# Gated layers of a cross-attention and feed-forward kernel: twelve contraction products placed over the steps of the local attention in another order

## The chip, the cores and the metric

One core of a Trainium2 chip runs the whole program. The metric is device time in microseconds (us) of one execution, as the median of several.

## The reference, cut to what matters

The program takes 2048 rows of 256 features through a cross-attention, a feed-forward with butterfly matrices, a second cross-attention, and two gated layers with local attention. Only the gated layers are touched. Each of the two computes:

```python
h = shift_token(x)                     # second half of the features from the row before
q, k, v = split(h @ wqkv, 3)           # 8 heads of 64
q, k = rotary_xpos(l2norm(q) * qs, l2norm(k) * ksc)
o = local_attention(q, k, v)           # windows of 128, each sees itself and the one before
x = x + o @ wo                         # called y_mid in the kernel
h = shift_token(x)
h = layernorm(h) * lg + lb
a, g = split(h @ w1 + b1, 2)           # 682 hidden each
x = x + (a * gelu(g)) @ w2 + b2        # "contraction" below is this product with w2
```

## The kernel before, in words

Each layer works through four chunks of CH = 512 rows, so there are eight chunks, numbered 0 to 7 over both layers (NCH = 4, LAYERS = 2). Two chunks are in work at a time: the attention of the front chunk f, and the feed-forward of the chunk behind it, b = f - 1. `iterations` calls `body(f, lf, b, lb)` for f = 0 (nothing behind), 1 to 7, and once more for the last feed-forward alone. Every engine runs its own in-order program of this kind, and semaphores tie them together.

One body on TensorE (PE) is: eight projections `project` (queries and keys), with `mean` of the chunk behind after the first and `variance` after the fourth; the list MIDDLE of values, expansions of the chunk behind and spreads of the inverse norms; then the local attention, a loop of SLOTS + WEIGH = 21 steps u = 0 to 20; then two `output` products (L1835).

The attention has 16 slots (4 windows times 4 pairs of heads). In step u TensorE issues, in this order:

- `scores(u)`, L1802, for u below 16;
- `weigh(u - 5)`, L1824, for u from 5 on;
- `turn(u - 3)`, L1811, four transposes, for u from 3 to 18;
- one contraction product, L1871, of the chunk behind: `contract(m, j)` adds hidden block j (HT1 = 6 blocks, the last of 42 rows) into output half m (DT = 2), so there are twelve.

Around these, VectorE (DVE) masks slot u and finds its extreme (L2073), takes the reciprocal of the sums (L2081) and copies every odd transposed slot (L2087). ScalarE (ACT) takes the exponential of slot u (L1970), then, in the step in which a window's last slot has been weighed (u = 8, 12, 16, 20), copies the window's output (`o`, L1976), and then copies every even transposed slot (L1982), which falls in odd steps. GpSimd (POOL) normalises (L2123). There is one buffer for transposed slots, so `turn(t)` waits for the copy of slot t - 1, and `weigh` of a window's first slot waits for the copy of the window before.

`finish(m)` on VectorE (L2061) adds half m of the contraction to the residual stream `y` and raises `y_done`. After its sixteen normalisations GpSimd waits for `y_done` of both halves, then runs `split_rows(f + 1)`: for each half of the features a cast (L2152) and a subtraction (L2155), which the first `project` of the next body needs. In the body of f = 3 GpSimd then splits the second layer's `wqkv` (L2145, L2147); project of chunk 4 waits for the first two of these four instructions. In the bodies of f = 0 and f = 4 it splits `w1` in the same way.

SyncE (SP) is one queue. Per body it loads the next rotary table (L1717, 1 MB), which ScalarE scales (`scale_table`, L1921) before it copies the first projection (L1934), and then moves each projected unit by four small transfers (L1728) that VectorE's `sine` (L1996) waits for. At the end of its pass for f = 4 it waits until both contraction halves of the chunk behind are full, loads the second layer's `w2` (L1702, L1703), and only then comes to the next table.

Of the kernel before, what the change touches and what calls it, by code (L numbers as in the profile page):

```python
# [15 lines left out]
DT = D // P  # L16
# [16 lines left out]
HT1 = -(-HID1 // P)  # L33
# [10 lines left out]
def hid_rows(j):  # L44

    return P if j < HT1 - 1 else LASTH
# [1512 lines left out]
WPC = CH // WIN  # L1559
SLOTS = WPC * PAIRS  # L1560
TURN, WEIGH = 3, 5
FINISH_AT = (HT1 + 1, 2 * HT1 + 1)
KW = CH + WIN
LOADED = 5 + LAYERS * 2 * 2 * 3
PARTS = [(k, term) for k in range(DT) for term in ((0, 0), (1, 0), (0, 1))]
# [14 lines left out]
def layers_phase(nc, tag, a, wqkv, y, y_mid, resid, resid_at, resid_dram, cst, ident, ones_mean, eps):  # L1580
# [4 lines left out]
    with Scope(nc, tag) as s:  # L1585
# [86 lines left out]
        def back_free(pe, c, pos):  # L1672

            if pos < 2:
                pe.wait_ge(y_done, DT * c + pos + 1)
            elif pos == 2:
                pe.wait_ge(centred, DT * (c + 1))
            elif pos == 3:
                pe.wait_ge(std_done, c + 1)
            else:  # L1680
                j, i = divmod(pos - 2 - BACK_AG, 2)
                pe.wait_ge(gated if i else gelued, HT1 * c + j + 1)
# [66 lines left out]
        def _(pe):  # L1749
            def project(c, l, j):  # L1750
                ring_free(pe, c, j)
                if j == 0:
                    pe.wait_ge(staged, 2 * DT * (c + 1))
                if j == 0 and isinstance(c, int) and c == NCH:
                    pe.wait_ge(qkv_split, 2)
                for i, (k, (w, x)) in enumerate(PARTS):
                    last = pe.matmul(ring[:, j % 2, :], wqkv[w][:, k, j * P:(j + 1) * P], y_parts[x][:, k, :],
                                     start=i == 0, stop=i == len(PARTS) - 1)
                last.then_inc(ring_full, 1)

            def norm_sums(c, half):
                pe.wait_ge(squared, UNITS * c + GROUPS * (half + 1))
                if half == 0 and not (isinstance(c, int) and c == 0):
                    pe.wait_ge(o_copied, WPC * c)
                for i in range(GROUPS):
                    last = pe.matmul(ov[GROUP * i:GROUP * (i + 1), :, :].rearrange("p m q -> p (m q)"),
                                     cst["sel"][:, GROUPS * half + i, :], sq[:, i, :], start=half == 0, stop=half == 1)
                last.then_inc(n2_part, 1)
# [69 lines left out]
            def mean(c, l):  # L1838
                pe.wait_ge(mid_done, DT * (c + 1))
                back_free(pe, c, 0)  # L1840
                for k in range(DT):
                    last = pe.matmul(back[:, 0, :], ones_mean[:, :], y_mid[:, k, toks(c, l, k)], start=k == 0, stop=k == DT - 1)
                last.then_inc(back_full, 1)

            def variance(c):
                pe.wait_ge(hsquared, c + 1)
                back_free(pe, c, 1)
                for k in range(DT):
                    last = pe.matmul(back[:, 1, :], ones_mean[:, :], gel[:, k, :], start=k == 0, stop=k == DT - 1)
                last.then_inc(back_full, 1)  # L1850
# [14 lines left out]
            def contract(c, l, m, j):  # L1865
                if j == 0:
                    back_free(pe, c, BACK_Y + m)
                    pe.wait_ge(gated, HT1 * (c + 1))
                    pe.wait_ge(w2_in, 32 * (l + 1))
                n = hid_rows(j)  # L1870
                last = pe.matmul(back[:, m, :], w2[0:n, j, m * P:(m + 1) * P], hid[0:n, j, :], start=j == 0, stop=j == HT1 - 1)  # L1871
                if j == HT1 - 1:
                    last.then_inc(back_full, 1)

            def body(f, lf, b, lb):
                if f is None:
                    mean(b, lb)
                if f is not None:
                    for j in range(UNITS):
                        project(f, lf, j)  # L1880
                        if j == GROUPS:
                            norm_sums(f, 0)
                        if j == 0 and b is not None:
                            mean(b, lb)
                        if j == 3 and b is not None:
                            variance(b)
                    norm_sums(f, 1)
                if f is None:
                    variance(b)
                for kind, n in MIDDLE:  # L1890
                    if kind == "E" and b is not None:
                        expand(b, lb, n)
                    if kind == "V" and f is not None:
                        values(f, n)
                    if kind == "B" and f is not None:
                        spread_inverse(f, n)
                if f is not None:
                    for u in range(SLOTS + WEIGH):
                        if u < SLOTS:
                            scores(f, u)  # L1900
                        if u >= WEIGH:
                            weigh(f, u - WEIGH)
                        if TURN <= u < SLOTS + TURN:
                            turn(f, u - TURN)
                        if b is not None and u < DT * HT1:
                            contract(b, lb, *divmod(u, HT1))
                    for m in range(DT):
                        output(f, m)
                else:
                    for u in range(DT * HT1):  # L1910
                        contract(b, lb, *divmod(u, HT1))
# [80 lines left out]
        def _(dve):  # L1992
# [6 lines left out]
            def body(f, lf, b, lb):  # L1999
# [59 lines left out]
                def finish(m):  # L2059
                    dve.wait_ge(back_full, BACK * b + BACK_Y + m + 1)  # L2060
                    dve.scalar_tensor_tensor(y[:, m, toks(b, lb, 0)], back[:, m, :], b2[:, lb, m:m + 1], y_mid[:, m, toks(b, lb, 0)],  # L2061
                                             ALU.add, ALU.add).then_inc(y_done, 1)
                if f is not None:
                    first = isinstance(f, int) and f == 0
                    for u in range(SLOTS + WEIGH):
                        if u < SLOTS:
                            mask = cst["mask_first"] if isinstance(f, int) and f % NCH == 0 and u < PAIRS else cst["mask"]
                            dve.wait_ge(st_full, SLOTS * f + u + 1)
                            if u >= PB:
                                dve.wait_ge(tp_full, SLOTS * f + u - PB + 1)  # L2070
                            dve.sem_inc(masking, 1)
                            for h in range(2):
                                dve.tensor_tensor_reduce(probs[:, u % PB, h, :], st(u)[:, h, :], mask[:, 0:2 * WIN], scale=-QK_SCALE,  # L2073
                                                         scalar=TOP, op0=ALU.add, op1=ALU.min,
                                                         accum_out=low[:, u % 4, h:h + 1]).then_inc(masked, 1)
                        if 1 <= u <= SLOTS:
                            t = u - 1
                            dve.wait_ge(exped, SLOTS * f + t + 1)
                            if t >= 4 or not first:
                                dve.wait_ge(p_normed, SLOTS * f + max(t - 3, 0))  # L2080
                            dve.reciprocal(rden[:, t % 4, :], den[:, t % 4, :]).then_inc(inverted, 1)  # L2081
                        if TURN <= u < SLOTS + TURN and (u - TURN) % 2:
                            t = u - TURN
                            dve.wait_ge(tp_full, SLOTS * f + t + 1)
                            if t >= PB:
                                dve.wait_ge(av_done, SLOTS * f + t - PB + 1)
                            dve.tensor_copy(probs_t[:, t % PB, :, :], tp[:, :, :]).then_inc(pt_copied[1], 1)  # L2087
                        if b is not None and u in FINISH_AT:
                            finish(FINISH_AT.index(u))
                    if first:  # L2090
                        dve.wait_ge(small_in, 16 * NLOADS)
                    for m in range(DT):
                        dve.wait_ge(ring_full, RING * f + RING_USES.index(("O", m)) + 1)
                        dve.tensor_tensor(y_mid[:, m, toks(f, lf, 0)], ring[:, RING_USES.index(("O", m)) % 2, :], y[:, m, toks(f, lf, 0)],
                                          ALU.add).then_inc(mid_done, 1)
                else:
                    for m in range(DT):
                        finish(m)
# [262 lines left out]
```

## Time and profile before

| | |
|---|---|
| Time, median of 3 runs | 2241.51 us (2239.05 to 2242.14) |
| The profiled execution | 2235.04 us, its span 2233.2 us |
| PE busy | 2056.2 us (92%) |
| DVE, ACT, POOL busy | 1293.1, 1014.3, 1426.0 us |
| Mean granted TensorE clock | 0.981 of full speed |

The profiled execution is 6.5 us shorter than the median, and 1.8 us of it lie outside its span. The gated layers run from about 1395 to 2218 us of the span, one body for some 99 us. Busy shares are averages over stages, and the end of a matrix product is modelled, so starts are the safer numbers. The idle time in brackets stands before an instruction, with the instruction that ended it.

### The profile page before, as it was taken

The numbers are of one execution on the slowest core, as the hardware profiler recorded it, in microseconds if no ns is written. First come the engines' busy times: TensorE is split into PE (matmuls) and PEld (weight loads), VectorE is DVE, ScalarE is ACT, GpSimd is POOL, SyncE is SP. The second block draws the span as 40 slices with busy tenths as digits, with TensorE's granted clock in tenths as the row PEclk, the third lists the DMA queues.
The fourth block names the chain that finished last, engine by engine and source line by source line (L and its number), as shares of the span: only waits on it lengthen the run. The fifth ranks groups of instructions, "written<-read, shape, count | busy, mean of one in ns | idle before, by whom it ended". The sixth has DMA issues, their size and how long they took to land. (4 is left out here: it accounts for less than half of the span.)

```text
span 2233.2 us, 29757 instructions
## 1 busy us (share of the span) xinstructions
PE 2056.2 (92%) x10466; PEld 1107.1 (50%) x10466; DVE 1293.1 (58%) x2512; ACT 1014.3 (45%) x1700; POOL 1426.0 (64%) x809
## 2 busy tenths in 40 slices
PE   6899999999988989999999996889898998989986
PEld 4345454454446734444445442455545555555544
DVE  5666666676354456666667634555646364654643
ACT  2444544544455344454454441454454545445441
POOL 3189999999855118999999984563434646353421
PEclk9999999999999999999999998799999999999998
DMA  5000000000120000000000014310102112010102
GB/s 163 4 1 10 11 10 6 10 11 10 53 85 0 1 10 1 10 10 11 6 10 10 11 52 150 104 39 20 38 19 85 27 47 70 20 38 19 38 1 75
DMA packets 58971, 72.35 MB, mean 32 GB/s; under 512 B 22435, under 2 KB 33880, under 8 KB 58328
## 3 DMA queue, kind: packets, MB, share of 16 engines
q1 hardware_dynamic: 54540, 69.01, 10.2%
q10 hardware_dynamic: 4300, 1.64, 0.3%
q8 instruction: 76, 1.25, 0.2%
q14 instruction: 55, 0.45, 0.1%
HBM read 41.14 MB, written 12.58 MB: 24 GB/s over the span
## 5 line engine op out<-in xcount | busy, mean ns | idle before, releaser
L718 POOL TENSOR_TENSOR att_psum_p<-att_probs,att_psum_p 128x1024 f32<-128x1024 f32 (+1 forms) x342 | 811.3, 2372 | 61.3 <-ACT att_probs L786 17.7
L839 DVE TENSOR_REDUCE att_mx<-att_ring 128x1 f32<-128x400 f32 (+1 forms) x1024 | 521.8, 567 | 259.5 <-PE att_ring L945 257.3
L786 ACT ACTIVATE att_probs<-att_st 128x1024 f32<-128x1024 f32 (+1 forms) x416 | 416.5, 1023 | 330.4 <-PE att_st L977 239.6
L999 PE MATMUL att_av<-att_probs,att_v 128*64 128x512 f32 (+1 forms) x1664 | 400.1, 605 | 0.0
L2123 POOL TENSOR_TENSOR l_raw<-l_raw,l_rden 128x512 f32<-128x512 f32 x128 | 132.8, 1039 | 251.5 <-DVE l_rden L2081 251.5
L945 PE MATMUL att_ring<-att_k_hi,att_q_hi 64*128 64x400 f32 (+1 forms) x1024 | 268.5, 406 | 11.2 <-DVE att_kd L822 5.6
L945 PEld LDWEIGHTS att_ring<-att_k_hi,att_q_hi 64*128 64x128 f32 x1024 | 145.5, 184 | 183.9 <-DVE att_mx L839 107.1
L977 PE MATMUL att_st<-att_q_hi,att_kd_hi 64*128 64x512 f32 (+1 forms) x832 | 198.7, 426 | 2.2 <-ACT att_v L778 1.4
L999 PEld LDWEIGHTS att_av<-att_probs,att_v 128*64 128x64 f32 (+1 forms) x1664 | 102.7, 136 | 192.6 <-issue 166.5
L1970 ACT ACTIVATE l_raw<-l_raw,l_low 128x256 f32<-128x256 f32 x256 | 127.8, 500 | 125.5 <-DVE l_low L2073 124.7
L977 PE MATMUL att_st<-att_q_lo,att_kd_hi 64*128 64x512 f32 (+1 forms) x832 | 181.7, 392 | 0.0
L977 PE MATMUL att_st<-att_q_hi,att_kd_lo 64*128 64x512 f32 (+1 forms) x832 | 181.1, 391 | 0.0
L2073 DVE CUSTOM_DVE_ANT_0 l_raw<-l_banks,all_mask 128x256 f32<-128x256 f32 x240 | 92.2, 421 | 115.9 <-PE l_banks L1802 112.9
L875 DVE RECIPROCAL att_s_sb<-att_s_sb 128x128 f32<-128x128 f32 x128 | 118.7, 937 | 64.4 <-ACT att_s_sb L799 64.4
L2117 POOL TENSOR_TENSOR l_raw<-l_raw,all_table 128x512 f32<-128x512 f32 x64 | 100.1, 1564 | 79.4 <-DMA l_t_sin<-l_raw 79.3
L718 POOL TENSOR_TENSOR att_psum_p<-att_probs 128x1024 f32<-128x1024 f32 x32 | 77.4, 2417 | 106.7 <-ACT att_probs L786 106.7
L2120 POOL TENSOR_TENSOR l_raw<-l_raw,l_t_sin 128x512 f32<-128x512 f32 x64 | 86.3, 1349 | 59.2 <-DVE l_t_sin L1996 56.2
L977 PEld LDWEIGHTS att_st<-att_q_hi,att_kd_hi 64*128 64x128 f32 (+1 forms) x832 | 85.9, 180 | 67.5 <-issue 31.8
L1996 DVE SCALAR_TENSOR_TENSOR l_t_sin<-l_t_sin,all_scales,all_table 128x512 f32<-128x512 f32 x64 | 68.2, 1065 | 64.7 <-DMA l_t_sin<-l_raw 64.7
L1871 PE MATMUL l_back<-l_hid,l_w 128*128 128x512 f32 x192 | 100.5, 613 | 1.2 <-issue 1.0
L1802 PE MATMUL l_banks<-l_kr,l_qr 64*128 64x256 f32 x512 | 101.2, 440 | 0.2 <-DVE l_low L2073 0.2
L1811 PE MATMUL l_tp<-all_ident,l_raw 128*128 128x128 f32 x512 | 84.3, 288 | 17.4 <-ACT l_raw L1982 14.9
(254 smaller groups left out, 3430.2 us busy)
## 6 DMA issues: line engine op xcount, KB each, us to landing
l_t_sin<-l_raw SPq DMA_DIRECT2D x256, 64.0 KB, 2.0
o_scratch<-att_o_sb SPq DMA_DIRECT2D x32, 256.0 KB, 2.4
all_table<-in_c_rotary_dram SPq DMA_DIRECT2D x8, 1024.0 KB, 5.6
all_wqkv<-in_L_ffn_wqkv_dram SPq DMA_DIRECT2D x2, 1536.0 KB, 9.4
l_w<-in_L_ffn_w_dram SPq DMA_DIRECT2D x2, 1364.0 KB, 6.7
load_xin<-in_x_dram SPq DMA_DIRECT2D x4, 512.0 KB, 8.2
ctx_hn<-o_scratch SPq DMA_DIRECT2D x8, 256.0 KB, 4.9
ffn_o<-o_scratch SPq DMA_DIRECT2D x2, 1024.0 KB, 7.9
```

Source lines behind the costliest of these rows:

```text
L718: pool.tensor_tensor(psum_p[0:rows, g % 2, :, :], probs[0:rows, n % PBUFS, :, :], a[0:rows], ALU.add).then_inc(summed, 1)
L786: act.activation(probs[0:rows, n % PBUFS, :, :], st[0:rows, n % 2, :, :], ACT.Exp, scale=DH ** -0.5).then_inc(exped, 1)
L839: dve.reduce_max(mx[:, g % 2, 4 * h + u, t:t + 1], ring[:, (r + h) % RINGS, 0:MCOLS[t][1]], AX.X).then_inc(ring_read, 1)
L875: dve.reciprocal(part, part).then_inc(inverted, 1)
L945: pe.matmul(ring[:, (r + h) % RINGS, 0:m], q_hi[g % QBUFS][halves[h], u * P:(u + 1) * P], k_hi[pair % 2][halves[h], c0:c0 + m], start=True ...
L977: last = pe.matmul(st[0:rows, n % 2, h, :], a[halves[h], keys], x[halves[h], :], start=kt < 2 and i == 0, stop=kt >= 2 and i == 2, skip_gr ...
L999: last = pe.matmul(av[halves[h], :], v[0:rows, kt, cols], probs[0:rows, n % PBUFS, h, :], start=kt == 0, stop=kt == KT - 1)
L1802: last = pe.matmul(bank[:, h, :], qr[head, m, w * WIN:(w + 1) * WIN], kr[head, m, w * WIN:(w + 2) * WIN], start=True, stop=True)
L1871: last = pe.matmul(back[:, m, :], w2[0:n, j, m * P:(m + 1) * P], hid[0:n, j, :], start=j == 0, stop=j == HT1 - 1)
L1970: last = act.activation(probs[:, u % PB, h, :], probs[:, u % PB, h, :], ACT.Exp, scale=-1.0, bias=low[:, u % 4, h:h + 1], accum_out=den[:, ...
L2117: pool.tensor_tensor(raw[:, j, :], raw[:, j, :], table[:, 2 * i, :], ALU.mult).then_inc(cos_done, 1)
L2123: pool.tensor_tensor(probs[:, u % PB, :, :], probs[:, u % PB, :, :], rden[:, u % 4, :].unsqueeze(2).broadcast_to([P, 2, 2 * WIN]), ALU.mul ...
```

## The change

`CONTRACT_AT` lists the step at which each of the twelve contraction products is issued. They stood at steps 0 to 11. Now half 0 is at steps 0, 1, 2, 4, 6, 8 and half 1 at 10, 16, 17, 18, 19, 20. `finish(0)` moves from step 7 to step 9 of VectorE's loop, and `finish(1)` from step 13 to behind the loop. The work is the same; the tail body (feed-forward alone) is untouched, and body f = 0 has no contraction.

```diff
-FINISH_AT = (HT1 + 1, 2 * HT1 + 1)
+CONTRACT_AT = (0, 1, 2, 4, 6, 8, 10, 16, 17, 18, 19, 20)
+FINISH_AT = 9
...
-                        if b is not None and u < DT * HT1:
-                            contract(b, lb, *divmod(u, HT1))
+                        if b is not None and u in CONTRACT_AT:
+                            contract(b, lb, *divmod(CONTRACT_AT.index(u), HT1))
...
-                        if b is not None and u in FINISH_AT:
-                            finish(FINISH_AT.index(u))
+                        if b is not None and u == FINISH_AT:
+                            finish(0)
+                    if b is not None:
+                        finish(1)
```

## Rows read from the trace of the kernel before

**Rows 1.** Timeline of PE, chunk 2: start, duration, instruction, and the idle time before it.

```profile
1628.34 0.70 PE L1802 MATMUL l_banks<-l_kr,l_qr 64*128 64x256 f32 x4
...
1631.78 0.63 PE L1811 MATMUL l_tp<-all_ident,l_raw 128*128 128x128 f32 x4 [0.63 <-ACT l_raw L1982]
...
1633.20 0.70 PE L1802 MATMUL l_banks<-l_kr,l_qr 64*128 64x256 f32 x4
...
1638.54 0.70 PE L1802 MATMUL l_banks<-l_kr,l_qr 64*128 64x256 f32 x4
...
1655.55 0.66 PE L1824 MATMUL l_ov<-l_raw,l_v 128*64 128x128 f32 x8 [0.97 <-ACT l_o L1976]
...
1658.54 0.70 PE L1802 MATMUL l_banks<-l_kr,l_qr 64*128 64x256 f32 x4
...
1660.35 0.67 PE L1824 MATMUL l_ov<-l_raw,l_v 128*64 128x128 f32 x8
1662.01 0.63 PE L1811 MATMUL l_tp<-all_ident,l_raw 128*128 128x128 f32 x4 [0.99 <-ACT l_raw L1982]
...
1666.33 0.66 PE L1824 MATMUL l_ov<-l_raw,l_v 128*64 128x128 f32 x8 [0.19 <-DVE l_raw L2087]
1667.80 7.11 PE L1835 MATMUL l_banks<-l_o,l_wo 128*128 128x512 f32 x16 [0.80 <-ACT l_o L1976]
1674.34 0.79 PE L1757 MATMUL l_banks<-l_y_hi,all_wqkv_hi 128*128 128x512 f32 x1
```

**Rows 2.** Timeline of PE, chunk 0, steps 11 to 14, without contraction products.

```profile
1452.11 0.70 PE L1802 MATMUL l_banks<-l_kr,l_qr 64*128 64x256 f32 x4
...
1455.57 0.63 PE L1811 MATMUL l_tp<-all_ident,l_raw 128*128 128x128 f32 x4 [0.35 <-ACT l_raw L1982]
...
1457.38 0.67 PE L1824 MATMUL l_ov<-l_raw,l_v 128*64 128x128 f32 x8 [0.55 <-ACT l_o L1976]
...
1458.56 0.70 PE L1802 MATMUL l_banks<-l_kr,l_qr 64*128 64x256 f32 x4
```

**Rows 3.** Timeline of PE, chunks 3, 4 and the last body.

```profile
1766.96 7.11 PE L1835 MATMUL l_banks<-l_o,l_wo 128*128 128x512 f32 x16 [0.80 <-ACT l_o L1976]
...
1849.51 0.69 PE L1871 MATMUL l_back<-l_hid,l_w 42*128 42x512 f32 x1
...
2187.17 0.80 PE L1861 MATMUL l_back<-l_hn_hi,l_w_hi 128*128 128x512 f32 x1 [7.73 <-DVE l_hn_lo L2023]
```

**Rows 4.** Timeline of DVE, end of chunk 2 and start of chunk 3.

```profile
1655.59 0.73 DVE L2061 SCALAR_TENSOR_TENSOR all_y<-l_back,l_b,all_y_mid 128x512 f32 x1
...
1688.96 1.88 DVE L1996 SCALAR_TENSOR_TENSOR l_t_sin<-l_t_sin,all_scales,all_table 128x512 f32<-128x512 f32 x1 [1.19 <-DMA l_t_sin<-l_raw]
```

**Rows 5.** Timeline of POOL, end of chunk 3: first cast of the rows, then the second layer's weights.

```profile
1761.82 0.61 POOL L2152 CAST l_y_hi<-all_y 128x512 fp32r<-128x512 f32 x1
...
1765.82 1.89 POOL L2145 CAST all_wqkv_hi<-all_wqkv 128x2048 fp32r<-128x2048 f32 x1
1767.79 4.52 POOL L2147 TENSOR_TENSOR all_wqkv_lo<-all_wqkv,all_wqkv_hi 128x2048 fp32r<-128x2048 f32 x1
```

**Rows 6.** Windows of all engines in the last body; PEclk is the third number from the end.

```profile
2188.00:2190.00 2.00, 2.00 (x6) 1.52 (x6) 0.00 (x0) 0.00 (x0) 0.00 (x0) 0.50 0.00 0
2190.00:2192.00 2.00, 2.00 (x10) 1.66 (x9) 0.38 (x1) 0.69 (x1) 0.00 (x0) 0.99 0.00 0
```

**Rows 7.** Timeline of SP, chunk 4: issue of w2 and of the next table.

```profile
1850.66 0.37 SPq L1702 DMA_DIRECT2D l_w<-in_L_ffn_w_dram  x1
...
1851.64 0.61 SPq L1717 DMA_DIRECT2D all_table<-in_c_rotary_dram  x1
```

**Rows 8.** The tile all_table, 1840 to 1870 us: issue to landing of that transfer.

```profile
DMA to landing us min/median/max: 7.5/7.5/7.5
```

**Rows 9.** Timeline of ACT, end of chunk 2: table scaling, first copy of the next projection.

```profile
1668.59 1.32 ACT L1921 ACTIVATE all_table<-all_table,all_scales 128x512 f32<-128x512 f32 x2
...
1676.32 0.60 ACT L1934 ACTIVATE l_raw<-l_banks 128x512 f32<-128x512 f32 x1 [6.42 <-PE l_banks L1757]
```

## The prediction

> **What bounds the kernel now.** I read the page first: TensorE is busy 92% of the span, so what counts is TensorE's order and its waits. Then the list of waits for TensorE, then its timeline through one body, beside those of ScalarE, VectorE and GpSimd. The reader should see in [rows 1] that the attention of chunk 2 is a march of TensorE without holes while contraction products are in it: steps 5 and 6 together take 1638.54 - 1633.20 = 5.34 us, 2.67 each. Step 15, without one, takes 1660.35 - 1658.54 = 1.81. So a contraction product costs 2.67 - 1.81 = 0.86 us of TensorE. The holes are in the last five steps, 16 to 20 (the largest is 0.99, and 0.80 stands before the output product), at step 4 (0.63) and at step 13 (0.97). The change puts products where the holes are. The question is whether the steps that they leave can run at 1.81, and what else waited for the products to be done.
>
> **Step by step inside the attention.** First the law of an odd step. In an odd step ScalarE must take an exponential, which needs the scores and the mask of that step, before it may copy the even transposed slot, and the next step's transposes wait for that copy. The distance from the scores of an odd step to the transposes of the next is, in [rows 1], 1662.01 - 1658.54 = 3.47, and at step 3, 1631.78 - 1628.34 = 3.44. Chunk 0, which has no contraction, shows it in full flow [rows 2]: 1455.57 - 1452.11 = 3.46. Unhindered they would come after 1.81 + 0.63 + 0.60 = 3.04. A heavy odd step hides this chain, a light one does not, by 0.42. A second distance of the same length holds from the scores of step 12 to weigh of step 13, behind the window's copy.
>
> I count from the scores of step 5, t = 0 (1633.20). The product taken from step 3 gains nothing: the transposes of step 4 come 3.44 after the scores of step 3, which do not move, so the hole of 0.63 grows by the 0.86 saved. After such a hole the transposes and a product take 1633.20 - 1631.78 = 1.42.
>
> - Steps 5 and 6, 7 and 8, 9 and 10 (light, heavy): 3.46 + 1.42 = 4.88 a pair instead of 5.34. Three pairs: step 11 begins at 14.64.
> - Step 12: 14.64 + 1.81 = 16.45. Weigh of step 13 waits until 16.45 + 3.46 = 19.91. From that weigh to the next scores 1458.56 - 1457.38 = 1.18 [rows 2], so step 14 is at 21.09 and step 15 at 22.90. Before it was at 1658.54 - 1633.20 = 25.34: 2.44 gained.
> - Transposes of step 16: 22.90 + 3.46 = 26.36. With the first of the late products, 1.42: weigh of step 17 at 27.78. Steps 17 and 18 hold weigh, transposes, product: 0.60 + 0.59 + 0.86 = 2.05 each, to 31.88. Step 19 is weigh and product, 0.60 + 0.86 = 1.46: weigh of step 20 at 33.34. The output product follows at 33.34 + 1.46 = 34.80; the last window's copy would allow it 1667.80 - 1666.33 = 1.47 after the weigh [rows 1], the same.
>
> Before, the output product began at 1667.80 - 1633.20 = 34.60. So the chunk loses 0.20 us: the five holes at the end are filled, but four of five light steps give back half or all. The bounds: if no product fits a hole better than dense issue (0.95 behind each, as the starts of single products look, for the two last), +0.35; if the waits of the light steps do not appear, -1.0 (below). Seven bodies, f = 1 to 7, have both parts: 7 x 0.20 = 1.4 us, bounds -7 and +2.5.
>
> **The late finish(1).** Before, it was done long before GpSimd had its last normalisation. Now the last product starts at 33.34 + 0.60 = 33.94. A waiter was released 1850.66 - 1849.51 = 1.15 after the start of a last product [rows 3, 7], so finish(1) starts at 35.09 and ends 0.73 later [rows 4], and GpSimd may begin at about 35.9. What is queued behind that wait on GpSimd: the four row instructions, 1765.82 - 1761.82 = 4.00 [rows 5], to 39.9. The next projection comes 1674.34 - 1667.80 = 6.54 after the output product [rows 1], at 41.34. So in an ordinary body the delay is hidden by the output product, with 1.4 us to spare: nothing, and 7 us for each microsecond beyond it.
>
> In the body of f = 3 the cover is gone. Behind the rows stand the query and key weights of layer two; their end is 1767.79 + 4.52 - 1761.82 = 10.49 after the first cast [rows 5]. Before, that was 1772.31, and the projection came at 1766.96 + 6.54 = 1773.50 [rows 3], 1.2 later. Now it is 35.9 + 10.49 = 46.4 against 41.34: TensorE waits 5.05 us. All that follows in that body starts from this projection, so nothing takes it back.
>
> TensorE is also idle long enough to lose its clock. After 7.73 us of idle it came back at half speed (0.50, the 1.2 GHz level) and had full speed from 2190.2 on, so 3.0 us at half [rows 3, 6], a loss of 1.5. I take 1.3 here (the first projection and the mean are what counts, as VectorE's waits set the rest); bounds 0 and 3. The holes inside the attention, all under 1 us, are followed by products at their usual distances, so filling them gives back no clock; without the loss at the boundary the sum would be 1.3 lower.
>
> The Trainium skill has a rule for this ("TensorE: Matmul & The Clock Gate", section "Why this matters for your kernels"): a kernel should leave no long idle gap between bursts of products, because the engine falls to half clock in it. That rule speaks against this change at the boundary alone; taken for all the work up to full speed again it would make the 1.3 a full 1.5, and the trace agrees with it in the 7.73 us gap.
>
> **SyncE at f = 4.** Its wait for both halves ended in step 12; now it ends at 33.94 + 1.15 = 35.09. Two w2 loads, then the table 1851.64 - 1850.66 = 0.98 later, which landed 7.5 after issue with that same company [rows 7, 8]: 43.57. ScalarE scales for 1.32 [rows 9] and may copy the first projection at about 45.0. It copied at 1676.32 - 1633.20 = 43.12 before, now due at 43.32. That is 1.65 late. The copy is the start of the moves on SyncE and of the sines on VectorE, the fourth of which still waits 1.19 for a transfer [rows 4] right before the chain to the expansions, so it passes through: +1.65, bounds 0 and 3. The split of w1 on GpSimd, also later, ends before its first rotation could begin (nothing).
>
> **Sum.** 1.4 + 5.05 + 1.3 + 1.65 = 9.4 us. The profiled execution would go from 2235.04 to 2244.4; it is 6.5 below the median of the runs, and by that median the time is 2241.51 + 9.4 = 2250.9.
>
> **Rivals.**
>
> - *The light steps do not wait (faster).* ScalarE and VectorE are busy about half the time, and if the copies kept ahead, steps 3, 5, 7, 9 would each run at 1.81 and the hole at step 4 would not grow. Then step 5 begins 0.86 sooner; step 12 comes at 3 x (1.81 + 2.67) + 1.81 = 15.25 instead of 16.45: 1.2 sooner. The chunk gains 1.2 + 0.86 - 0.20 = 1.86, in seven 13.0, against 8.0 at the boundaries: -5.0, 2236.5. It turns faster by over 0.2% when the chunk gains more than (8.0 + 4.5) / 7 = 1.8. Against it: every light odd step in [rows 1, 2] keeps the 3.46. Chance 0.07.
> - *The boundary is hidden after all.* Were GpSimd free sooner, or the weights split before the wait, only 1.4 + 1.65 = 3.1 would stay: 2244.6. For it speaks only that the split was hidden before, by 1.2 us; against it the order of GpSimd's program. Chance 0.10.
> - *The rows come late in every chunk.* The 1.4 us to spare rests on an end of the product that is modelled. If finish(1) or the four GpSimd instructions are 2 us later together, each chunk loses 0.6 more, and the boundary 2: 2250.9 + 7 x 0.6 + 2 = about 2257. For it: VectorE and GpSimd then work beside each other. Chance 0.10.
> - *My forecast*, 2250.9, own range 2246 to 2254: 0.73.
>
> **How the numbers follow.** What this kernel's measurement can tell from no change is about 0.2%, 4.5 us: 2237.0 to 2246.0. Faster by more: half of the first rival, with some for what I have not seen, 0.06. Slower by more: most of the forecast and the third rival, 0.80. The rest, 0.14. The range reaches from the hidden boundary (2244) to the third rival (2257).
>
> **What would show it.** In the trace after: one idle time of some 5 us of TensorE before L1757 at the start of chunk 4, ended by L2147 on GpSimd; transposes of steps 4, 6, 8, 10, 12 each 3.46 after the scores before, with ScalarE's L1982 as releaser; the output product at 34.8 from step 5; no idle before L1757 elsewhere; the gap between L1921 and its old place in chunk 5. I am wrong if odd light steps run at 1.81 and are followed by no hole, if the split of the weights does not appear before that projection, or if L2155 ends a wait in every chunk.

## The result and the profile after

The changed kernel takes 2253.53 us (2250.13 to 2255.75, 5 runs) against 2241.51 us, a ratio of 1.0056 with a 95% interval of 1.0042 to 1.0071: 12.0 us slower. The forecast was 9.4 us slower, 2250.9. Its profiled execution took 2252.74 us, with a span of 2251.0.

Lines of the kernel after are one to three higher than before: L1812 is the transposes, L1836 the output product, L1872 the contraction, L1983 ScalarE's copy. First the timeline of PE in chunk 2, which answers to [rows 1]: start, duration, instruction, idle before it.

```profile
1631.69 0.63 PE L1812 MATMUL l_tp<-all_ident,l_raw 128*128 128x128 f32 x4 [1.50 <-ACT l_raw L1983]
...
1633.10 0.70 PE L1803 MATMUL l_banks<-l_kr,l_qr 64*128 64x256 f32 x4
...
1636.57 0.63 PE L1812 MATMUL l_tp<-all_ident,l_raw 128*128 128x128 f32 x4 [0.36 <-ACT l_raw L1983]
...
1637.99 0.70 PE L1803 MATMUL l_banks<-l_kr,l_qr 64*128 64x256 f32 x4
...
1651.23 0.63 PE L1812 MATMUL l_tp<-all_ident,l_raw 128*128 128x128 f32 x4 [0.36 <-ACT l_raw L1983]
...
1653.06 0.67 PE L1825 MATMUL l_ov<-l_raw,l_v 128*64 128x128 f32 x8 [0.56 <-ACT l_o L1977]
...
1659.52 0.63 PE L1812 MATMUL l_tp<-all_ident,l_raw 128*128 128x128 f32 x4 [0.99 <-ACT l_raw L1983]
...
1665.02 0.67 PE L1825 MATMUL l_ov<-l_raw,l_v 128*64 128x128 f32 x8
1665.62 1.13 PE L1872 MATMUL l_back<-l_hid,l_w 128*128 128x512 f32 x2
1666.67 0.67 PE L1825 MATMUL l_ov<-l_raw,l_v 128*64 128x128 f32 x8
1667.27 1.12 PE L1872 MATMUL l_back<-l_hid,l_w 42*128 42x512 f32 x2
1668.32 7.13 PE L1836 MATMUL l_banks<-l_o,l_wo 128*128 128x512 f32 x16
```

The hole at step 4 has grown from 0.63 to 1.50, and steps 6, 8, 10 and 12 have new ones of 0.36. A pair of a light and a heavy step takes 1637.99 - 1633.10 = 4.89. The small holes before the transposes and the output product of the last steps are gone. The largest, 0.99 before the transposes of step 16, is not: the product of that step stands behind it. From the scores of step 5 the output product comes after 1668.32 - 1633.10 = 35.22 instead of 34.60.

The list of waits of PE over the gated layers (1395 to 2218 us), before and then after: total, times, longest.

```profile
PE l_tp L1811 <- ACT l_raw L1982: 14.9, 26, 1.0
...
PE l_banks L1835 <- ACT l_o L1976: 6.4, 8, 0.8
```

```profile
PE l_tp L1812 <- ACT l_raw L1983: 29.9, 47, 1.5
...
PE l_banks L1758 <- POOL all_wqkv_lo L2150: 4.4, 1, 4.4
...
PE l_banks L1836 <- ACT l_o L1977: 0.8, 1, 0.8
```

What was won at the output product, 5.6 us, stands beside 15.0 us more of waiting for ScalarE's copy, and a wait for GpSimd is new. Here it is, in the timelines of PE and POOL at the start of chunk 4, which answer to [rows 3, 5].

```profile
1769.72 7.13 PE L1836 MATMUL l_banks<-l_o,l_wo 128*128 128x512 f32 x16
1781.25 0.77 PE L1758 MATMUL l_banks<-l_y_hi,all_wqkv_hi 128*128 128x512 f32 x1 [4.39 <-POOL all_wqkv_lo L2150]
1781.81 0.63 PE L1758 MATMUL l_banks<-l_y_hi,all_wqkv_lo 128*128 128x512 f32 x1
...
1770.65 0.61 POOL L2155 CAST l_y_hi<-all_y 128x512 fp32r<-128x512 f32 x1 [9.04 <-DVE all_y L2062]
...
1776.60 4.50 POOL L2150 TENSOR_TENSOR all_wqkv_lo<-all_wqkv,all_wqkv_hi 128x2048 fp32r<-128x2048 f32 x1
```

GpSimd sits idle 9.04 us for finish(1), starts the rows 0.9 us after the output product, and the projection comes 11.53 after it. Before, it stood here, 1773.51 - 1766.96 = 6.55 after the output product [rows 3]:

```profile
1773.51 0.79 PE L1757 MATMUL l_banks<-l_y_hi,all_wqkv_hi 128*128 128x512 f32 x1
```

The windows of all engines show the clock behind the hole (PEclk is the third number from the end), and the same level in a place where the change put nothing, at 1708 us:

```profile
1708.00:1710.00 2.00, 2.00 (x6) 1.52 (x6) 2.00 (x3) 0.00 (x0) 1.69 (x2) 0.50 0.00 0
1781.00:1783.00 2.00, 1.75 (x4) 1.49 (x5) 0.00 (x0) 0.00 (x0) 1.92 (x3) 0.50 0.07 17
1787.00:1789.00 2.00, 2.00 (x11) 1.60 (x10) 1.52 (x3) 0.56 (x2) 0.16 (x1) 1.00 0.27 66
```

Cut at the same instructions in every body, the two timelines of PE give this (us; P0 is the first projection of a chunk, E0 the first expansion, S0 the first scores):

| stretch | before | after | more, over the kernel |
|---|---|---|---|
| attention, S0 to output, chunks 1 to 7 | 44.54 to 44.63 | 45.16 to 45.41 | 4.5 |
| output to P0 of chunk 4 | 6.55 | 11.53 | 5.0 |
| output to P0, the others | 6.54 | 6.56 to 6.57 | 0.13 |
| P0 to E0, chunk 4 | 26.32 | 28.44 | 2.1 |
| P0 to E0, chunk 5 | 26.78 | 28.69 | 1.9 |
| E0 to S0, chunks 3 and 6 | 21.6 | 23.2, 23.1 | 3.1 |

The last row is the half clock at 1708 us and its like. It is not brought by the change: profiled again, the kernel before has it too, as the end of the experiments shows. Two bodies of seven have it in this profile.

### The profile page after: what moved, and what is told of

Its sections match the earlier page's. It is cut to its first block and busy times, and to the rows that moved or that the text cites. A ratio compares the mean times of both kernels' runs of the same rounds, so it can differ in the third digit from the quotient of the medians.

```text
span 2251.0 us, 29757 instructions
## 1 busy us (share of the span) xinstructions
PE 2063.6 (92%) x10466; PEld 1111.0 (49%) x10466; DVE 1297.0 (58%) x2512; ACT 1012.6 (45%) x1700; POOL 1426.1 (63%) x809
## 5 line engine op out<-in xcount | busy, mean ns | idle before, releaser
L945 PE MATMUL att_ring<-att_k_hi,att_q_hi 64*128 64x400 f32 (+1 forms) x1024 | 269.0, 406 | 11.3 <-DVE att_kd L822 5.6
L1812 PE MATMUL l_tp<-all_ident,l_raw 128*128 128x128 f32 x512 | 84.0, 288 | 30.4 <-ACT l_raw L1983 29.9
L1872 PE MATMUL l_back<-l_hid,l_w 128*128 128x512 f32 x192 | 101.3, 617 | 1.2 <-issue 0.9
L977 PEld LDWEIGHTS att_st<-att_q_lo,att_kd_hi 64*128 64x128 f32 (+1 forms) x832 | 92.0, 180 | 16.1
```

The source lines that it names most:

```text
L945: pe.matmul(ring[:, (r + h) % RINGS, 0:m], q_hi[g % QBUFS][halves[h], u * P:(u + 1) * P], k_hi[pair % 2][halves[h], c0:c0 + m], start=True ...
L977: last = pe.matmul(st[0:rows, n % 2, h, :], a[halves[h], keys], x[halves[h], :], start=kt < 2 and i == 0, stop=kt >= 2 and i == 2, skip_gr ...
```

## The experiments

All are compared with runs of the kernel before on the same chip.

**GpSimd splits the second layer's weights first.** In the body of f = 3 the split goes ahead of the wait and the rows.

```diff
-                pool.wait_ge(y_done, DT * (f + 1))
                 last_of_layer = isinstance(f, int) and f == NCH - 1
-                split_rows(f + 1, 1 if last_of_layer else lf)
                 if last_of_layer:
                     pool.wait_ge(qkv_in, 16)
...
+                pool.wait_ge(y_done, DT * (f + 1))
+                split_rows(f + 1, 1 if last_of_layer else lf)
```

> The changed kernel, but in the body of f = 3 GpSimd splits the second layer's wqkv before it waits for both halves of the contraction and splits the rows. My theory (the late finish(1) puts this split in front of the first projection of chunk 4): the hole of 4.39 us before that projection goes, and with it the 2.1 us of half clock behind it, so the time is 4.98 + 2.1 = 7 us under the changed kernel, about 2246.5 if that is 2253.5. Rival (the loss is in the attention's steps and this hole only replaces other idle time): no more than 1 us is won.

Measured: 2246.37 us, ratio 1.0027 (1.0017 to 1.0038), 7.2 us under the changed kernel's 2253.53, or 6.5 by the two ratios, as the two were measured beside different runs of the kernel before. P0 of chunk 4 follows the output product at the ordinary distance:

```profile
1771.93 7.13 PE L1836 MATMUL l_banks<-l_o,l_wo 128*128 128x512 f32 x16
1778.50 0.80 PE L1758 MATMUL l_banks<-l_y_hi,all_wqkv_hi 128*128 128x512 f32 x1
```

P0 to E0 is 26.37 again. The trace has both parts of the 7 us gone, so about half of the loss was this one place: shown.

**SyncE issues the table of chunk 5 first.** The wait for the contraction and the load of w2 go behind the next table.

```diff
+                if c == NCH + 1:
+                    sp.wait_ge(back_full, BACK * NCH)
+                    load_w2(1)
...
                     sp.wait_ge(back_full, BACK * (NCH - 1) + BACK_Y)
                     load_w1(1)
-                    sp.wait_ge(back_full, BACK * NCH)
-                    load_w2(1)
```

> The changed kernel, but SyncE issues the rotary table of chunk 5 before it waits for the contraction of chunk 3 and loads w2. My theory: the 1.9 us that P0 to E0 (first projection to first expansion) took longer in chunk 5 goes, the rest stays: about 2 us under the changed kernel, and the wait of TensorE for l_hn_lo in chunk 5 falls from 3.25 to 1.35. Rival (that wait is noise of the clock or of the transfers): it stays near 3 us.

Measured: 2254.38 us, 1.0062 (1.0049 to 1.0076): no gain in time. In the trace the wait for l_hn_lo in chunk 5 fell to what was expected; first the changed kernel, then this one:

```profile
1911.83 0.50 PE L1862 MATMUL l_back<-l_hn_hi,l_w_hi 128*128 128x512 f32 x1 [3.25 <-DVE l_hn_lo L2024]
...
1911.92 0.50 PE L1863 MATMUL l_back<-l_hn_hi,l_w_hi 128*128 128x512 f32 x1 [1.30 <-DVE l_hn_lo L2025]
```

but the same body's E0 to S0 took 23.13 instead of 21.59, half clock again. So the wait is seen to go in the trace, and its worth in time is not shown. The next experiment but one says how firm it is.

**Both orders.** The two edits above together.

> Both edits of order together. My theory: what is left is the attention itself, 7 x 0.62 = 4.4 us over the kernel before, so about 2246 less nothing else: 2245 to 2246, 0.2% over before; the two gains add. Rival (the attention's steps gain, and only the boundaries lose): it is faster than before.

Measured: 2247.5 us, 1.0030 (1.0020 to 1.0040), 7.0 over before, not 4.4, and no better than the first edit alone. Attention is 45.17 to 45.41 and nothing else in the bodies stands out but half clock behind E0 in three of them. It is slower than before, so the rival in which the attention gains is out. No wait accounts for the other 2.6 us of the 7.0, but the granted clock would account for most of them. It was 0.9780 in the mean of the nine runs and 0.9793 in the 22 of the kernel before, and these 22 are longer by 1.7 us for each 0.001 that they were granted less: about 2.1 us. This is an estimate, from clocks that are recorded to 0.001.

**One late product.** The kernel before, with its last product alone moved to step 20 and finish(1) behind the loop.

```diff
+CONTRACT_AT = (0, 1, 2, 3, 4, 5, 6, 7, 8, 9, 10, 20)
+FINISH_AT = (7, None)
...
```

> The kernel before with a single product moved, the last one from step 11 to step 20, and finish(1) behind the loop. My theory: step 11 runs light and its hole is swallowed by the one that stands at step 13 anyway, so 0.86 is won, and at step 20 the product costs 1.65 - 1.47 = 0.18: a chunk takes 44.56 - 0.68 = 43.9 us, 4.8 us won in seven. The boundary costs 4.9 of wait, 2.1 of clock and 1.9 of SyncE: +8.9. Sum +4.1, about 2245.6. Rival (the cost comes with the number of late products): the boundary costs a fifth, and the time falls under before by 3 us.

Measured: 2243.23 us, 1.0010 (1.0001 to 1.0019), 2.8 over before. The attention takes 43.88 in chunk 1, where 43.9 was expected, and at chunk 4 the boundary costs the full price with a single late product (output to P0 11.54, as with five, and P0 to E0 29.00 against 26.32):

```profile
1780.79 0.77 PE L1758 MATMUL l_banks<-l_y_hi,all_wqkv_hi 128*128 128x512 f32 x1 [4.41 <-POOL all_wqkv_lo L2150]
```

So what counts at chunk 4 is when the last product ends and not how many are late. The rival falls. The 1.9 us expected in chunk 5 did not come, though the table was issued as late, 1.08 after the output product. It landed sooner (ScalarE could scale it 6.99 after its issue, against 7.94 in the changed kernel), the first copy was 0.67 late instead of 1.62, and P0 to E0 took 26.70, which is no more than before:

```profile
1908.69 0.50 PE L1862 MATMUL l_back<-l_hn_hi,l_w_hi 128*128 128x512 f32 x1 [1.25 <-DVE l_hn_lo L2024]
```

Without these 1.9 us the expected sum is 2.2, near the 2.8 measured. In chunk 5 this stretch takes 26.6 to 27.4 also in kernels in which the table is no later than P0, so the delay by SyncE has no fixed price.

**Step 3 or step 4 emptied.** Two kernels with the same number of products in the loop; both put the displaced one at step 12, and finish stands at 7 and 13. The first list empties step 3, the second step 4.

```diff
+CONTRACT_AT = (0, 1, 2, 4, 5, 6, 7, 8, 9, 10, 11, 12)
...
+CONTRACT_AT = (0, 1, 2, 3, 5, 6, 7, 8, 9, 10, 11, 12)
```

> The kernel before with one product moved out of step 3: products at steps 0, 1, 2, 4 to 12, finish at 7 and 13. My theory (a light odd step is paid back by the wait for ScalarE's copy, and the hole at step 13 is free room): the hole before the transposes of step 4 grows from 0.63 to 1.5, the product in step 12 falls into the hole of 0.97; the attention stays at 44.56 to 44.7 us and the time at before's. Rival (a step without a product is a step of 1.81 us, and no step is free): the same total by chance, but then the scores of step 5 come 0.86 sooner after those of step 0.

> The same, but the emptied step is 4, the even one behind the hole: products at 0 to 3 and 5 to 12. My theory: the hole before the transposes of step 4 stays 0.63 and the whole 0.86 is won: the attention takes 43.7 us, seven times 0.86 = 6.0 us less than before, about 2234.5 if before is 2240.5. Rival (all steps are alike, as the number of products is the same as in empty3): the two kernels take the same time.

Measured: step 3 emptied 2242.58 us, 1.0006 (0.9995 to 1.0017); step 4 emptied 2237.22 us, 0.9976 (0.9964 to 0.9988). Attention 44.79 and 43.92, 0.87 apart: one product's price. The timelines of PE in chunk 2, from the scores of step 4 on, first with step 3 emptied, then with step 4:

```profile
1631.86 0.70 PE L1803 MATMUL l_banks<-l_kr,l_qr 64*128 64x256 f32 x4
1634.07 0.63 PE L1812 MATMUL l_tp<-all_ident,l_raw 128*128 128x128 f32 x4 [1.50 <-ACT l_raw L1983]
1635.49 0.70 PE L1803 MATMUL l_banks<-l_kr,l_qr 64*128 64x256 f32 x4
```

```profile
1633.00 0.70 PE L1803 MATMUL l_banks<-l_kr,l_qr 64*128 64x256 f32 x4
1634.34 0.63 PE L1812 MATMUL l_tp<-all_ident,l_raw 128*128 128x128 f32 x4 [0.64 <-ACT l_raw L1983]
1634.89 0.70 PE L1803 MATMUL l_banks<-l_kr,l_qr 64*128 64x256 f32 x4
```

A product taken out in front of a hole widens the hole by its own length; taken out behind it, it is won. With step 3 emptied the scores of step 5 come 9.96 after those of step 0, as before, so the first rival falls; the two times differ, so the second does. Both kernels have a hole of 0.19 at step 14 that was not expected (attention 0.23 above the expected 44.56 and 43.7), so the product at step 12 is not quite free.

**All products where there is room.** Even steps that a window's copy makes wait anyway (8, 12), odd steps, where the wait for ScalarE's copy hides behind the product, and 15, in front of the largest hole.

```diff
+CONTRACT_AT = (0, 1, 2, 3, 5, 7, 8, 9, 11, 12, 15, 16)
+FINISH_AT = (9, 17)
```

> All twelve products put where the law of the steps has room: 0, 1, 2, 3, 5, 7, 8, 9, 11, 12, 15, 16; finish(0) at 9, finish(1) at 17. My theory, by the same working as the prediction's: attention 42.7 us instead of 44.56, so 7 x 1.9 = 13 us won; the last half is ready 1.2 us too late for nothing, and the split of wqkv ends within 0.3 us of the first projection of chunk 4. About 2228, 0.6% under before. Rival (each body loses elsewhere what its attention gains, as VectorE and ScalarE set the pace): within 4 us of before.

Measured: 2233.45 us, 0.9965 (0.9952 to 0.9979): 8.4 us under before, the version that beats both. The attention takes 42.94 in chunk 2 where 42.7 was expected and 44.56 stood before; the hole of 0.99 at step 16 is filled. Below are the transposes of steps 4, 14 and 18; the last steps keep small holes and the 0.80 before the output product:

```profile
1635.53 0.63 PE L1812 MATMUL l_tp<-all_ident,l_raw 128*128 128x128 f32 x4 [0.64 <-ACT l_raw L1983]
...
1659.38 0.63 PE L1812 MATMUL l_tp<-all_ident,l_raw 128*128 128x128 f32 x4 [0.19 <-ACT l_raw L1983]
...
1667.05 0.63 PE L1812 MATMUL l_tp<-all_ident,l_raw 128*128 128x128 f32 x4 [0.18 <-ACT l_raw L1983]
```

Seven times 1.6 are 11.3 us; 2.9 of them do not arrive in the time, and no wait in the trace accounts for them. Most of them may be clock. The six runs were granted 0.9770 in the mean and the 23 of the kernel before 0.9786; these 23 are longer by 1.7 us for each 0.001 less, which makes about 2.7 us by estimate, about as firm as the one above. In the profile five of the seven bodies hold the 1.5 us of half clock behind E0. The theory holds for the attention and not for the whole 13 us; why this placement was granted less clock is open.

**The same with the weights first on GpSimd.**

> The same placement with the split of wqkv ahead of the rows on GpSimd. My theory: the order of GpSimd matters only where it comes late, so no more than 0.5 us under holes; with this placement finish(1) is early enough. Rival (the boundary keeps a cost of its own even so): 5 us or more under holes.

Measured: 2232.95 us, 0.9965 (0.9952 to 0.9978), the same. But output to P0 of chunk 4 is 8.11, not the 6.65 of the kernel above: in the shorter attention the four weight instructions now end after finish(1), and the rows come behind them. The order that cured the changed kernel costs 1.5 us here.

**The kernel before, and the changed one, once more.**

> The kernel before, unchanged, profiled once more. My theory (a stretch of half clock of 1.3 to 1.6 us comes and goes behind VectorE's wait in each body, and the first profile of before happened to hold none of them in bodies 0 to 6): this one shows some, with E0 to the first scores at about 23.1 us instead of 21.6 in two or three bodies, and attention of 44.55 to 44.63 as before. Rival (before never has them, and the change brought them): none, 21.6 everywhere.

> The changed kernel, unchanged, profiled once more. What belongs to the change must repeat: attention 45.17 to 45.26, output to first projection of chunk 4 at 11.5 us, 28.4 from there to the first expansion, about 28.7 in chunk 5. What does not belong to it need not: the half clock of 1.5 us in the bodies of chunks 3 and 6. Time 2253.5 again, within 2 us.

Measured: 2242.15 us (1.0001, 0.9992 to 1.0010) and 2255.34 us (1.0055, 1.0042 to 1.0069). The windows of all engines in the second profile of the kernel before show what its first did not hold:

```profile
1609.00:1611.00 2.00, 2.00 (x6) 1.52 (x6) 2.00 (x3) 0.00 (x0) 1.40 (x2) 0.50 0.00 0
```

E0 to S0 is 22.9 to 23.2 in six of its seven bodies and 21.7 in one; its profiled execution took 2244.59 us, 9.55 more than the first, and six times 1.5 are 9. Everything else repeats to 0.2 us, but for a chunk 0 that runs 2 us shorter. The changed kernel repeats attention 45.17 to 45.42, 11.54 and 28.47 at the boundary; chunk 5 has P0 to E0 of 27.53 this time, not 28.69; half clock behind E0 stands in chunks 3, 5 and 6. So the changed kernel has it in two or three bodies of seven and the kernel before in none or six: the change does not bring it.

**The second expansion ahead of the spreads.** The placement is that of the experiment with all products where there is room; in the list MIDDLE one entry moves.

```diff
-... ("E", 0), ("B", 0), ("B", 1), ("E", 1), ("B", 2), ...
+... ("E", 0), ("E", 1), ("B", 0), ("B", 1), ("B", 2), ...
```

> The placement of holes, and in MIDDLE the second expansion ahead of the first two spreads of the inverse norms, on all engines. My theory: the 2.6 us in which TensorE waits for l_inv_parts take half of that expansion (1.4 us), the half clock behind that wait comes less often, and a chunk is 1 to 1.4 us shorter: 7 to 10 us under holes, about 2225. Rival (VectorE sets the pace of this stretch, and its product of the second expansion now stands before its work on the spreads): no gain, or up to 1 us a chunk more.

Measured: 2234.29 us, 0.9964 (0.9951 to 0.9978), no better than that placement by the ratio. The half clock is gone from every body between 1450 and 2170 us, but E0 to S0 is 22.73 to 22.84 in each, 1.15 more than an undisturbed 21.6. The timeline of PE in one body shows two waits for VectorE in place of the one for l_inv_parts:

```profile
1709.70 0.50 PE L1862 MATMUL l_back<-l_hn_hi,l_w_hi 128*128 128x512 f32 x1 [1.89 <-DVE l_hid L2057]
...
1713.52 0.50 PE L1787 MATMUL l_banks<-l_inv_parts,all_sel_t 128*128 128x512 f32 x1 [1.71 <-DVE l_qr L2049]
```

My theory falls and the rival stands: VectorE sets the pace there, and what the clock gives back is lost in waits for it.

## Why the prediction was right, and where it was off

The sign, the range and the two mechanisms, the light odd step and the boundary, held. One term was mis-sized by more than its bound, and another has no fixed size. Step by step:

- *The law of the light odd step.* Right. After the change the transposes come 1636.57 - 1633.10 = 3.47 after the scores; holes of 0.36 stand at steps 6, 8, 10, 12, and the product taken from step 3 gave nothing (1.50 at step 4). The pair of kernels with step 3 or 4 emptied shows it by itself. "The five holes at the end are filled" is too much: the 0.99 at step 16 stays, as the sum itself had it. And the lower bound of -1.0 a chunk does not fit the first rival, which works out 1.86; none of the light steps 3, 5, 7, 9 and 11 ran without its wait.
- *The last five steps.* The term that was mis-sized. I let the two products of steps 19 and 20 cost 0.86 each behind a weigh, and the trace has 1666.67 - 1665.02 = 1.65 and 1668.32 - 1666.67 = 1.65 for weigh and product, not 1.46. The 0.86 was read in steps where transposes stand ahead of the product. That makes the chunk 0.62 worse instead of 0.20 (and outside my bound of 0.35), 4.5 us in seven instead of 1.4: the 3.1 us are more than the whole miss of 2.6, so that the sum came near is in part luck.
- *The late finish(1) in ordinary bodies.* Right: output to P0 grew by 0.03, and in chunk 2 the last row instruction ended 1.33 before the projection, where 1.4 was expected. Only f = 1 to 6 have a next projection, and f = 3 is the boundary, so a microsecond beyond that would have cost 5 us and not the 7 that I wrote.
- *The boundary.* Right: 4.98 measured for 5.05, ended by the split of wqkv, and gone when the order is changed.
- *The clock there.* Right in kind, low in size: P0 to E0 grew by 2.12, I had taken 1.3. The engine was granted 0.50 through the first projection and into the mean; windows of one microsecond show 0.50 up to 1786 and 0.84 behind it, so full clock came at about 1786.3, 5.1 us after it resumed. The second projection starts 1786.44 - 1781.25 = 5.19 after P0 instead of 1776.61 - 1773.51 = 3.10, which is the loss but for 0.03. The stretch of 3.0 us that I read in the last body was too short a guide. The Trainium skill ("TensorE: Matmul & The Clock Gate", section "Why this matters for your kernels") warns of just such a gap, and this trace agrees for 4.39 us of idle.
- *SyncE at f = 4.* The chain is there in this trace: the table is issued 1.07 after the output product, and the first copy follows P0 by 3.69 instead of 2.07, 1.62 late for 1.65 forecast (1.17 in the second profile). But it is no fixed +1.65 that passes through: with one late product the copy was 0.67 late and nothing arrived at E0. What it adds to the time is not shown either: taking it away changed no time that can be measured.

The sum by the trace is 4.5 + 5.0 + 0.13 + 2.1 + 1.9 = 13.6 for the first profile, 12.5 with the 0.8 that chunk 5 shows in the second, against 12.0 measured. The difference of the two first spans, 17.8, is larger mainly because the first profile of before happened to hold no half clock in its middle bodies.

## What to carry to other kernels

Work moved into an idle place is won only if the place it leaves is not itself a cover: take a piece out in front of a wait and the wait grows by as much. Look up the price of a piece in the company in which it will stand. And follow the last of the moved work: its end was the start of a chain on another engine, hidden with 1.3 us to spare in the ordinary bodies and exposed by 5.0 in the one where that engine had more to do, and one late piece paid as much for that wait as five.

## What the runs showed of the hardware

TensorE's clock was not the same behind the same wait. In two executions of one and the same kernel the stretch behind the 2.6 us wait for l_inv_parts was granted 0.50, the 1.2 GHz level, for some 3 us in none of seven bodies (first profile of before) or in six (second). That costs 1.5 us each time, and the two executions are 9.55 us apart, about as much as the whole change.

The granted clock of a whole run shows it too. Of the 23 runs of the kernel before that stand beside the emptied steps, the six at 0.977 took 2243.6 to 2245.4 us, and the two at 0.981 and 0.982 took 2237.1 and 2237.2. This is why a single span is no verdict here, and why a few microseconds that no wait explains should be looked for in the clock.
